# A routed feed-forward kernel: the order of gate matmuls, down product, z copies and normalisation in its first phase

### What is the reference?

```
x: (4, 2048, 256), 8192 tokens;  xn = layernorm(x)
# recurrent layer
combined = xn @ W_in + b_in;  embed, state_in = combined[..., :256], combined[..., 256:]   # 8 states
gate = sigmoid(combined @ W_g + b_g)
state_t = gate_t * state_(t-1) + (1 - gate_t) * state_in_t          # scan over 2048 tokens
s = concat(embed, states) @ W_out + b_out
# feed-forward: shared expert z, and 4 of 32 experts for each token
scores = softmax(xn @ wg.T); best 4 of 8 groups, then best 4 experts; weights w from their scores
y[token] += w * (silu(xe @ w1[e]) * (xe @ w3[e])) @ w2[e]            # each expert: up to 1280 tokens
z = (silu(xn @ sw1) * (xn @ sw3)) @ sw2
out = x + s * silu(y + z)
```

### Which lines change?

On TensorE the gate matmuls of pair p + 1 come before the down product of pair p - 1, between h1 and h3 of pair p. On ScalarE both halves now have one order: silu, gates, z copies, states, normalisation, act_high. Before, half 0 had gates, normalisation, z copies, states; half 1 had z copies, gates, normalisation, states.

```diff
                     def meanwhile():
+                        if has_next:
+                            gate_inputs(p + 1, 1 - i)
                         if not is_zero(p):
                             down(p - 1, w_hl[1], [(z_ready, 2 * p - 2)])
-                        if has_next:
-                            gate_inputs(p + 1, 1 - i)
...
                     silu(p)
-                    if i == 1:
-                        take_z(p - 1)
                     if has_next:
                         gates(p + 1)
-                    if not is_last(g):
-                        normalise(g + 1, turn + (slot + 1) // SLOTS, (slot + 1) % SLOTS, range(2 * i, 2 * i + 2))
-                    if i == 0 and not is_zero(g):
+                    if not is_zero(p):
                         take_z(p - 1)
                     if has_next:
                         states_high(p + 1, 1 - i)
+                    if not is_last(g):
+                        normalise(g + 1, turn + (slot + 1) // SLOTS, (slot + 1) % SLOTS, range(2 * i, 2 * i + 2))
                     act_high(p)
```

### Where does the old version spend its time?

How to read it: one execution, slowest core, us unless ns; L and a number is a source line. 1 busy time by engine, 2 the same in 40 slices (tenths; PEclk the granted TensorE clock), 3 DMA queues, 4 the chain that set the end, 5 groups by cost and what they waited for, 6 DMA issues and landing times.

```text
span 1137.2 us, 30446 instructions
## 1 busy us (share of the span) xinstructions
PE 974.0 (86%) x7933; PEld 952.5 (84%) x7933; DVE 812.0 (71%) x2696; ACT 588.7 (52%) x1314; POOL 744.8 (65%) x600
## 2 busy tenths in 40 slices
PE   5898788788885079999999999999999999999800
PEld 3888788788784079999999999999999999999800
DVE  5678788777767047777777777777777777777658
ACT  4867778677673034444444444444444444444333
POOL 1067767777777726656766766766757657576785
PEclk8889899899898579999999999999999999999955
DMA  9133433333434358778877788778887888887579
GB/s 312 51 117 135 144 132 133 138 143 134 142 140 167 132 164 175 153 159 177 157 153 159 150 162 185 152 152 178 159 183 152 163 181 158 182 162 155 72 234 373
DMA packets 157605, 183.96 MB, mean 162 GB/s; under 512 B 19273, under 2 KB 147314, under 8 KB 157554
## 3 DMA queue, kind: packets, MB, share of 16 engines
q0 software_dynamic: 55936, 79.89, 36.1%
q1 hardware_dynamic: 100992, 103.50, 30.5%
q10 hardware_dynamic: 626, 0.01, 0.0%
HBM read 85.63 MB, written 101.35 MB: 164 GB/s over the span
## 4 chain that ended last, share of the span: by engine, by line
PE 68%; DVE 13%; issue 7%; ACT 5%; DMA 3%; POOL 2%; SPq 0%; DVEq 0%; ACTq 0%; POOLq 0%
PE h L647 13%; PE h L649 13%; PE h L648 13%; PE yb L667 7%; PE yb L665 7%; PE yb L666 7%; PE xt L631 6%; POOL slot_rows L541 2%; DVE s_all L1384 2%; DMA x_all<-L_attn_x 2%; DVE s_all L1381 2%; DVE raw L1128 1%; ACT L857 1%; DVE act L1115 1%; DVE e_marked L1187 1%
## 5 line engine op out<-in xcount | busy, mean ns | idle before, releaser
L647 PE MATMUL h<-xh,w_hl 128*128 (+1 forms) x1392 | 413.2, 297 | 2.1 <-DVE xl L1109 1.8
L649 PE MATMUL h<-xl,w_hl 128*128 (+1 forms) x1392 | 400.4, 288 | 0.0
L648 PE MATMUL h<-xh,w_hl 128*128 (+1 forms) x1392 | 398.3, 286 | 0.0
L541 POOL DMA_INDIRECT slot_rows<-rows,dest_idx x256 | 255.1, 997 | 122.0 <-issue 74.6
L559 POOL DMA_INDIRECT y_sum<-rows,y_idx x128 | 203.8, 1593 | 181.6 <-DMA y_sum<-yw,y_idx 106.7
L886 ACT ACTIVATE acth<-act 128x256 fp32r<-128x256 f32 x348 | 125.9, 409 | 309.9 <-PE yb L667 305.8
L647 PEld LDWEIGHTS h<-xh,w_hl 128*128 128x128 f32 x1392 | 269.5, 194 | 3.3 <-issue 2.7
L648 PEld LDWEIGHTS h<-xh,w_hl 128*128 128x128 f32 x1392 | 270.4, 194 | 0.0
L649 PEld LDWEIGHTS h<-xl,w_hl 128*128 128x128 f32 x1392 | 270.2, 194 | 0.0
L1122 DVE TENSOR_TENSOR actl<-act,acth 128x256 fp32r<-128x256 f32 x348 | 132.2, 421 | 148.8 <-ACT acth L886 148.7
L665 PE MATMUL yb<-w_hl,acth 128*128 128x256 f32 x696 | 199.8, 287 | 8.4 <-DVE actl L1122 5.7
(11 more groups left out here) (214 smaller groups left out, 1450.2 us busy)
## 6 DMA issues: line engine op xcount, KB each, us to landing
rows<-slot_rows SPq DMA_DIRECT2D x143, 289.0 KB, 3.8
raw<-L_ffn_w SPq DMA_DIRECT2D x96, 256.0 KB, 3.8
slot_rows<-rows SPq DMA_DIRECT2D x32, 289.0 KB, 3.4
x_all<-L_attn_x SPq DMA_DIRECT2D x16, 512.0 KB, 6.0
y_sum<-yw SPq DMA_DIRECT2D x32, 256.0 KB
out<-s_all SPq DMA_DIRECT2D x32, 256.0 KB, 6.5
slot_rows<-rows,dest_idx POOLq DMA_INDIRECT x256
w_hl<-y_sum POOLq DMA_DIRECT2D x12, 256.0 KB, 6.8
```

The costliest lines, as they stand in the source:

```text
L541: ins = pool.indirect_dma_start(slot_rows, bass.IndirectOffsetOnAxis(dest_idx[slot][:, t, k:k + 1], 0), rows[slot][:, t, :], None, bounds_ ...
L647: mm(out, high, xh[:, k, cols], start=(k == 0), stop=False)
L648: mm(out, low, xh[:, k, cols], start=False, stop=False)
L649: ins = mm(out, high, xl[:, k, cols], start=False, stop=(k == KD - 1))
```

### What were the times without the change?

| What | Before |
|---|---|
| median of 3 runs | 1140.22 us |
| profiled execution: its own time, span | 1139.09 us, 1137.2 us |
| busy: PE, DVE, ACT, POOL | 974.0, 812.0, 588.7, 744.8 us |
| first and last start of a scatter (L541) | 61.53 us, 396.15 us |
| PE's wait for the first expert rows (L631) | 36.6 us |
| mean granted clock of TensorE in 40 to 440 us | 0.88 |

### Did it help?

The kernel needs nearly the same time, 0.45% more.

| | Before | After |
|---|---|---|
| median of 13 runs each | 1141.81 us | 1146.59 us |
| ratio | | 1.0045, 95% interval 1.003 to 1.006 |
| profiled execution: its own time, span | 1139.09, 1137.2 us | 1152.91, 1151.0 us |
| first and last start of a scatter | 61.53, 396.15 us | 66.98, 409.39 us |
| first and 15th of the 16 writes of scatter indices | 60.42, 350.96 us | 65.87, 363.64 us |

The change made the kernel slower by 0.45%, about 5 us. The state product is the matmul (L703) that adds the states' share to s; the 14 halves of each kind leave out the first and the last ones.

What follows compares the result with a forecast made beforehand. GpSimd's scatters were taken to bound the first phase. First dispatch some 0.5 us earlier plus about 2 of 5.9 us of GpSimd's waits gave 2.5 us off 1140.2, so 1137.7 us, range 1134 to 1142.

Steps and rivals of the forecast that it cites:

- The step that failed: Odd halves: normalisation now stands ahead of act_high; h3, logits and transposes still precede the state product; 0.4 to 0.6 us saved.
- 0.4 to 0.6 us saved in each odd half: Odd halves: with both moved, gates start about 1.3 us earlier on ScalarE, of which 0.4 to 0.6 us is saved.
- GpSimd sets the end of the first phase: First phase: GpSimd's 256 indirect scatters, 0.98 to 1.0 us each plus 0.3 us of issue, set its end.
- The bound of 5.9 us on the gain: GpSimd after first dispatch: the change can return at most its 5.9 us of index waits, plus time before the first scatter.
- The wait forecast for even halves: TensorE, even halves: gate matmuls placed first wait 1.1 us for xl, fitting in 1.6 us idle before the state product.
- The earlier gates: ScalarE, odd halves: with both moved, gates start about 1.3 us earlier.
- the 2.5 us forecast: Whole kernel: 2.5 us off 1140.2, so 1137.7 us.
- its two terms: Start and loop: first dispatch some 0.5 us earlier, and about 2 of GpSimd's 5.9 us of waits gone.
- One premise: Even halves: the recurrence waits for routing on VectorE, so earlier gates give nothing.
- The way to slower that was named: Even halves: new wait lowers granted clock, matmuls go from 0.12 to 0.21 us apart, kernel about 1155 us; slower 0.15.

### Why was the prediction wrong?

**The main cause.** In each half ScalarE normalises two tiles of rows, and TensorE transposes just these rows at the end of the same half, ahead of the state product (the matmuls that add the states' share to s) and of the next up product. The change puts the normalisation (1.09 us for two tiles) behind the high part of the states, which comes out of the recurrence and is nearly the last link of the half. So the transposes wait for it, 24.8 us in 25 halves where it was 0.8 us, and all that TensorE has behind them waits too: the even halves grew by 1.05 us in the mean, a group from 20.75 to 21.27 us. Moving the normalisation back ahead of the z copies, with all else of the change kept, turned the loss into a gain (0.9972 of the kernel before, 0.9958 to 0.9985); moving it alone in the old kernel cost 3.1%, with groups of 23.40 us, of which the rest of the change wins 2.1 us back.

**The step that failed.** The prediction noted the late normalisation only as standing ahead of act_high, the high part of the activations, and took the transposes as TensorE work that would be done when the states came. So it put the cost of moving the normalisation at nothing, with "0.4 to 0.6 us saved in each odd half" and nothing lost in an even one. In fact ten of 14 even halves grew from 9.5 to between 10.4 and 10.8 us, and the other four grew too. The odd halves did become 0.46 us shorter in the mean, but that the number came out is luck: at the full clock they took 9.2 to 9.3 us where they had taken 9.4, and at 0.84 they took 10.5 to 10.8 where they had taken 10.7 to 11.0; the rest goes with the clock, with seven of 14 at full speed instead of four, and nothing in the forecast counted on that. With the normalisation back ahead of the z copies an odd half at the full clock took 8.6 us, so the late one costs some 0.7 us there as well. The rows were read for the two moves that the change was about (gates, z copies), and not for the reader of what was pushed back to make room. The counts in the code would have told it: the transposes of pair p + 1, which stand right ahead of the state product of pair p, wait for 2p + 4 normalised tiles. Four tiles are made in setup and two in each half, so the last two of them are those that ScalarE makes beside the states for that same state product.

The Trainium skill, on the page "PSUM — Partial Sum Buffer", section "Engine vs sequencer instructions", says that ScalarE's queue is strictly first in, first out and that matmuls start and complete in program order. The trace agrees for TensorE: in one even half the states were complete at 256.53 us, and the state product started at 257.93, 0.41 us behind the start of the transposes that stood before it.

**What was right.** GpSimd sets the end of the first phase: from the start of its last scatter to the end of the span it is 741.1 to 742.2 us in all eight kernels. From scatter to scatter it takes 1.29 us as a rule and 1.30 in the mean of the kernel before where no longer wait holds it up (spacings under 2 us), 20.8 us for a group, and the loop costs time only where a group takes longer than that:

| Kernel | Mean group, us | 14 x (group - 20.8), us | Measured against before, us |
|---|---|---|---|
| old order, only the normalisation moved back | 23.40 | 36 | +36 |
| the change, act_high ahead of the normalisation | 22.54 | 24 | +27 |
| the change, down product first in even halves | 22.13 | 19 | +17 |
| the change | 21.27 | 7 | +5 |
| the change, transposes behind the state product | 20.70 | none | +3 |
| before | 20.75 | none | 0 |
| old order, only TensorE's order changed | 20.52 | none | -3 |
| the change, normalisation ahead of the z copies | 20.05 | none | -3 |

(Measured is the ratio times 1142 us, less 1142. A group's mean is from one profiled execution, the times from medians, which is why they agree only to some us. The 3 us of the kernel with 20.70 lie ahead of the first scatter: 34.7 us from the first state product to the first indices, where it was 32.1.) Below GpSimd's pace a shorter group gains nothing: the kernel with 20.05 us is no faster than the one with 20.52. The bound of 5.9 us on the gain, which is what GpSimd had waited for indices behind its first scatter, held as well.

The wait forecast for even halves, the gate matmuls standing still for the high and low parts of the input, came (18.2 us in 13 waits, 1.4 us each), and in most of these halves it did fit into time in which TensorE had waited anyway: with TensorE's new order alone, where that wait was 18.6 us, ten of 14 even halves took 9.5 us as before, and the kernel was 0.25% faster. The earlier gates came too: they start 0.1 to 0.7 us after silu's end in odd halves, where it was 1.5 to 2.8 us. With the normalisation ahead of the z copies the change gives 0.28%, some 3 us, close to the 2.5 us forecast, and by its two terms: GpSimd's waits for indices behind the first fell from 5.9 to 3.0 us, and the first indices came 30.7 us behind the first state product instead of 32.1. But TensorE's new order alone gives as much within the noise, so no run shows that the earlier gates shorten the kernel; they shorten only the group. The term missing from the sum was the cost of the normalisation. One premise was wrong without harm: earlier gates were to give nothing in an even half, yet with the normalisation ahead of the z copies early even halves took 9.0 us instead of 9.5.

**The way to slower that was named** was not the one that came: it let the new wait in even halves lower the granted clock. But over 60 to 360 us the mean clock is 0.92 before and 0.91 after, and TensorE's new order alone shows 0.98 with the same wait. Of the 16 even halves 13 ran at 1.00 before and 11 after, and the ten that grew from 9.5 us to 10.4 or more ran at 1.00 in both.

### What carries over to other kernels?

When instructions are put ahead, list what is pushed back, and for each look up who reads it and when: the cost sits at the reader of the delayed piece, here another engine's transposes in the same half. A filler that runs in the shadow of another engine's latency (here 1.1 us of normalisation during VectorE's recurrence) was free only in that place. And a loop that feeds a slower engine gains nothing below that engine's pace (here 20.8 us a group), while what it takes above it is paid in each round; so a reordering there has little to win and much to lose.

### What did the runs show of the hardware?

The granted clock of TensorE followed from the order of work and not from its amount: over 60 to 360 us its mean was 0.98 with only TensorE's order changed, 0.92 before, 0.91 with the change and 0.87 with the down product first in even halves, with the same matmuls in all. The timed executions bear it out: the mean clock of a whole execution was 0.937 to 0.944 in all 12 with TensorE's order changed, 0.924 to 0.934 in those of the kernel before, 0.922 to 0.935 with the change and 0.912 to 0.917 in the five with the down product first. The Trainium skill, on the page "TensorE: Matmul & The Clock Gate", section "Part 1: The HAM clock gate (the "warmup" mystery)", gives two clocks, 1.2 and 2.4 GHz; a mean of 0.84 over a half is then a mix of both. The trace agrees, with matmuls of 0.41 us beside others of 0.28 in such a half. What makes the clock fall in one odd half of the changed kernel and not in another stays open.
